# A cross-attention block: transposes in TensorE's prologue, butterfly weights by quarters, another queue order, and keys loaded by halves

**Profile.** How to read it: one execution, slowest core, us unless ns; L and a number is a source line. 1 busy time by engine, 2 the same in 40 slices (tenths; PEclk the granted TensorE clock), 3 DMA queues, 4 the chain that set the end, 5 groups by cost and what they waited for, 6 DMA issues and landing times.

```text
span 263.2 us, 9303 instructions
## 1 busy us (share of the span) xinstructions
PE 231.1 (88%) x3741; PEld 150.4 (57%) x3741; DVE 207.5 (79%) x400; ACT 187.5 (71%) x391; POOL 160.1 (61%) x235
## 2 busy tenths in 40 slices
PE   6848969989948999999899999999989999989772
PEld 4632625556714666667566665666656667655452
DVE  5867665989843978989699999989999998893440
ACT  2520124888934868888788997999879889999641
POOL 5486511599870899657976785897749579300100
PEclk9995577999985999999999999999999999999998
DMA  6678993699999999959992422699127960000001
GB/s 186 214 239 204 215 179 72 195 259 310 238 216 298 289 333 304 320 160 286 270 347 90 117 82 71 204 297 283 72 82 281 373 230 4 2 2 2 2 0 47
DMA packets 30204, 48.56 MB, mean 184 GB/s; under 512 B 5687, under 2 KB 21351, under 8 KB 29647
## 3 DMA queue, kind: packets, MB, share of 16 engines
q1 hardware_dynamic: 24847, 35.71, 47.7%
q0 software_dynamic: 2624, 9.44, 11.0%
q10 hardware_dynamic: 2688, 2.79, 4.2%
HBM read 34.29 MB, written 13.63 MB: 182 GB/s over the span
## 4 chain that ended last, share of the span: by engine, by line
PE 44%; DVE 16%; SPq 9%; issue 8%; ACT 8%; DMA 8%; POOL 5%; POOLq 0%; DVEq 0%
PE ps_o L1275 12%; DVE smax L886 9%; PE ps_c L1222 8%; PE ps_a L1237 6%; ACT probs L752 6%; SPq L365 6%; PE ps_a L1167 5%; DMA stage_w<-in_w_down 4%; PE ps_a L1159 4%; DMA kstack<-k_scratch 3%; DVE krest L873 1%; SPq L405 1%; POOL qrest L580 1%; POOL qf L579 1%; DMA k_scratch<-kparts 1%
## 5 line engine op out<-in xcount | busy, mean ns | idle before, releaser
L886 DVE TENSOR_REDUCE smax<-ps_c 128x1 f32<-128x512 f32 x256 | 160.0, 682 | 27.6 <-PE ps_c L1222 26.6
L752 ACT ACTIVATE probs<-ps_a 128x512 f32<-128x512 f32 x256 | 139.0, 599 | 23.7 <-PE ps_a L1237 21.0
L1222 PE MATMUL ps_c<-kstack,qstack 64*128 64x512 bf16 (+1 forms) x256 | 84.2, 402 | 13.0 <-DMA kstack<-k_scratch 4.9
L1275 PE MATMUL ps_o<-probs,vt 128*9 128x128 f32 x2048 | 81.4, 275 | 2.9 <-ACT probs L752 1.5
L1237 PE MATMUL ps_a<-qstack,kstack 64*128 64x128 bf16 (+1 forms) x928 | 74.7, 219 | 1.0 <-DVE krest L873 0.8
L1275 PEld LDWEIGHTS ps_o<-probs,vt 128*9 128x9 f32 x2048 | 43.6, 90 | 25.8 <-ACT probs L752 8.8
L1222 PEld LDWEIGHTS ps_c<-kstack,qstack 64*128 64x128 bf16 (+1 forms) x256 | 23.4, 94 | 49.6 <-issue 28.5
L1237 PEld LDWEIGHTS ps_a<-qstack,kstack 52*128 52x128 bf16 (+1 forms) x928 | 50.5, 94 | 1.9 <-DVE krest L873 1.4
L529 POOL CAST kparts<-krest 128x512 bf16<-128x512 f32 x12 | 7.3, 612 | 29.4 <-DVE krest L873 29.4
L536 POOL TENSOR_TENSOR kparts<-krest,kparts 128x512 bf16<-128x512 f32 x16 | 18.5, 1158 | 5.2 <-DVE kparts L878 4.2
L557 POOL TENSOR_TENSOR t_rstd<-t_mom,neg_half 128x1 f32<-128x1 f32 x8 | 4.5, 565 | 25.0 <-DVE t_mom L945 24.8
(11 more groups left out here) (140 smaller groups left out, 252.8 us busy)
## 6 DMA issues: line engine op xcount, KB each, us to landing
kstack<-k_scratch SPq DMA_DIRECT2D x21, 448.0 KB, 9.1
k_scratch<-kparts SPq DMA_DIRECT2D x72, 128.0 KB, 4.3
stage_w<-in_w_up POOLq DMA_DIRECT2D x9, 512.0 KB, 7.4
stage_w<-in_w_down POOLq DMA_DIRECT2D x9, 512.0 KB, 6.1
ctxT<-in_ctxT SPq DMA_DIRECT2D x16, 256.0 KB, 7.5
kstack<-in_mask SPq DMA_DIRECT2D x4, 1024.0 KB, 10.8
kstack<-k_scratch SPq DMA_DIRECT2D x3, 416.0 KB
k_first<-kparts ACTq DMA_DIRECT2D x4, 256.0 KB, 2.7
```

What stands on the lines that cost most here:

```text
L752: nc.scalar.activation(probs[:, n % PROBS, e, h, :], ring(("key", n, e, h)), ACT.Exp).then_inc(p_ready[h], 1)
L886: nc.vector.tensor_reduce(smax[:, g % 2, e, h, c:c + 1], ps_c[:, n % 3, :], AX.X, ALU.max).then_inc(a_max, 1)
L1222: nc.tensor.matmul(ps_c[:, n % 3, :], qstack[at, p, S * b:S * b + S], kstack[at, b % 2, p, 512 * c:512 * c + 512], start=True, stop=True). ...
L1275: ins = nc.tensor.matmul(ps_o[32 * j:32 * j + DK + 1, 0:S], vt[:, b % VT, 4 * c + t, 4 * z + j, :], probs[:, n % PROBS, e, h, 128 * t:128 ...
```

**Old kernel.**

| what | before |
|---|---|
| time, median of 3 (lowest to highest) | 270.05 us (266.71 to 271.63) |
| the profiled execution: its time, its span | 265.06 us, 263.2 us |
| busy: TensorE, VectorE, ScalarE, GpSimd | 88%, 79%, 71%, 61% |
| granted TensorE clock, mean | 0.945 |
| traffic | 48.56 MB, mean 184 GB/s |
| chain that ended last: TensorE, VectorE, SyncE's queue, ScalarE, DMA, GpSimd | 44%, 16%, 9%, 8%, 8%, 5% |

**Computes.**

```python
x = x + xattn(layernorm(x), ctx, ctx, mask)   # softmax(q k^T / sqrt(8)) v, then Wo
x = x + attn(layernorm(x))                    # one head of 128 over the 128 rows
# ffn: 128 -> 512, butterfly of 9 stages, gelu, butterfly of 9 stages, 512 -> 128
h = layernorm(x) @ W_exp + b_exp
h = butterfly(h, up_weights, 512)
h = gelu(h + up_bias, approximate=False)
h = butterfly(h, down_weights, 512)
x = x + h @ W_con + b_con + down_bias
```

**Modification.**

- TensorE: 70 instead of 28 filling transposes before the first score tile (FILL), and 6 (HOLD) behind each of the prologue's score pairs that no other work follows.
- Butterfly weights: the seven stages of small stride come as four quarters, one for 32 partitions each, all seven in one load; the two of large stride as before, in one load. The host lays the factors out contiguously. In the low stages W_exp and W_con lie with four rows and a quarter of the columns on a partition, so each passes once through `y_scratch` between its low and its high stages. Stages are spread over groups and places by a new QUOTA.
- Queue: key loads of groups 2 and 3 of batch 0 move wholly from ScalarE's queue to SyncE's; the query stores, the context loads, the block weights, the saved queries and W_exp change places.
- Keys: `get_k` loads each pair by halves of 1024 keys, with a semaphore for each half; the first group of batch 1 issues its first half after chunk 1, ahead of chunks 2 and 3.

```diff
-        stage_w = sb("stage_w", [128, 2, 2 * HID])
+        stage_w = sb("stage_w", [128, HIGH, 2 * HID])
...
-        WARM, FILL, KEEP = 24, 28, 12
+        WARM, FILL, HOLD, KEEP = 24, 70, 6, 12
...
-        QUOTA = (0, 2, 1, 2, 1, 2, 1, 2, 1, 2, 1, 2, 1, 2, 0, 0)
+        QUOTA = ((0, 0, 0), (0, 0, 1), (0, 0, 1), (0, 0, 2), (0, 0, 2), (0, 0, 1), (0, 0, 1), (0, 0, 1), (0, 0, 1), (0, 0, 2), (0, 0, 1), (0, 0, 2), (0, 0, 2), (0, 0, 2), (0, 0, 1), (0, 0, 0))
...
+        def get_half(eng, b, z, half):
+
+            if (z, half) == (0, 0):
+                eng.wait_ge(ones_out, 16 * (b if b < 2 else B - 1))
             if z == 0:
-                eng.wait_ge(ones_out, 16 * (b if b < 2 else B - 1))
-                for c in range(CHUNKS):
+                for c in range(2 * half, 2 * half + 2):
                     eng.wait_ge(k_out[c], 32 + 96 * b)
             mem = k_scratch[b].rearrange("h r k -> (h r) k")
+            keys = slice(KEYS // 2 * half, KEYS // 2 * (half + 1))
+            landed = (k_in, k_in_rest)[half][b % 2][z]
             for p in (2 * z, 2 * z + 1):
                 rows = PAIR_ROWS if p < PAIRS - 1 else 2 * MEM_ROWS
-                eng.dma_start(kstack[SLOT_ROW[0]:SLOT_ROW[0] + rows, b % 2, p, :],
-                              mem[2 * MEM_ROWS * p:2 * MEM_ROWS * p + rows, :]).then_inc(done, 16)
+                eng.dma_start(kstack[SLOT_ROW[0]:SLOT_ROW[0] + rows, b % 2, p, keys],
+                              mem[2 * MEM_ROWS * p:2 * MEM_ROWS * p + rows, keys]).then_inc(landed, 16)
...
-            get_k_first(sp, 2, 0, CHUNKS, k_in[0][2], (0,))
-            get_k_first(sp, 3, 0, CHUNKS, k_in[0][3], (0,))
-            put_ones(sp, 1)
-            put_chunk(1, 0)
-            for c in range(2):
-                load_ctx(2, c)
+            get_k_first(sp, 2, 0, CHUNKS, k_in[0][2])
             put_q(sp, 1, 0, 3)
             put_q(sp, 1, 4, 2)
             put_q(sp, 1, 3, 1)
+            for c in range(2):
+                load_ctx(2, c)
+            get_k_first(sp, 3, 0, CHUNKS, k_in[0][3])
+            put_ones(sp, 1)
+            put_chunk(1, 0)
+            get_q(sp, 1, (0, 1), 0, PAIRS, q_in[1])
+            put_chunk(1, 1)
+            load_ctx(2, 2)
+            get_half(sp, 1, 0, 0)
+            put_chunk(1, 2)
             sp.dma_start(block_y[:, 0, :], b_exp.rearrange("o (p c) -> (o p) c", p=BLOCKS)).then_inc(in_block, 16)
             sp.dma_start(block_w[:], w_block).then_inc(in_block, 16)
             sp.dma_start(q_full, qf[:]).then_inc(q_saved, 16)
-            sp.dma_start(up_y[:, 0, :], w_exp).then_inc(in_block, 16)
-            put_chunk(1, 1)
-            load_ctx(2, 2)
-            put_chunk(1, 2)
             put_chunk(1, 3)
-            get_q(sp, 1, (0, 1), 0, PAIRS, q_in[1])
-            get_k(sp, 1, 0, k_in[1][0])
+            get_half(sp, 1, 0, 1)
             load_ctx(2, 3)
-            get_k(sp, 1, 1, k_in[1][1])
+            get_k(sp, 1, 1)
+            sp.dma_start(up_y[:, 0, :], w_exp).then_inc(in_up, 16)
...
+            def load_low(turn):
+
+                size = LOW * HID // 2
+                gp.dma_start(stage_w[:].rearrange("p a w -> p (a w)")[:, 0:size],
+                             w_low[turn].rearrange("q s w -> q (s w)").unsqueeze(0).broadcast_to([D // HB, HB, size])).then_inc(in_low, 16)
+
+            def load_high(turn):
+                gp.dma_start(stage_w[:].rearrange("p s w -> p (s w)"), w_high[turn].rearrange("s w -> (s w)").partition_broadcast(128)).then_inc(in_high, 16)
...
+            def stage(n):
+
+                up = n < STAGES
+                y = up_y if up else down_y
+                order = n if up else n - STAGES
+                low = order < LOW if up else order >= HIGH
+                at = order if up == low else order - (LOW if up else HIGH)
+                s = 2 ** (n if up else 2 * STAGES - 1 - n)
+                rows = HB if low else 1
+                size = HID // rows
+                weights = stage_w[:].rearrange("p a w -> p (a w)")[:, 2 * size * at:2 * size * (at + 1)]
+                shape = [128, rows, size // (2 * s), 2, s]
+                w0, w1 = (weights[:, size * e:size * e + size].rearrange("p (n i s) -> p n i s", i=2, s=s).unsqueeze(1).broadcast_to(shape)
+                          for e in range(2))
+                yr = y[:, n % 2, :].rearrange("p (r n i s) -> p r n i s", r=rows, i=2, s=s)
+                first, second = (yr[:, :, :, e:e + 1, :].broadcast_to(shape) for e in range(2))
+                va, vb = (t[:].rearrange("p (r n i s) -> p r n i s", r=rows, i=2, s=s) for t in (bf_a, bf_b))
                 link(nc.gpsimd.tensor_tensor(va, w0, first, ALU.mult), wait=False)
                 link(nc.gpsimd.tensor_tensor(vb, w1, second, ALU.mult))
-                added = nc.gpsimd.tensor_tensor(y[:, (turn + 1) % 2, :], a, b, ALU.add)
-                if done is None:
-                    link(added)
+                nc.gpsimd.tensor_tensor(y[:, (n + 1) % 2, :], bf_a[:], bf_b[:], ALU.add).then_inc(stage_done, 1)
+
+            def save_y(n):
+
+                up = n == LOW
+                y = (up_y if up else down_y)[:, n % 2, :]
+                gp.wait_ge(stage_done, n)
+                if up:
+                    gp.dma_start(y_scratch[0].rearrange("q (r e) l -> r q (e l)", e=HB), y).then_inc(y_saved, 16)
+                    load_high(0)
                 else:
-                    added.then_inc(done, 1)
-                    if turn + 2 < 2 * STAGES:
-                        load_stage(turn + 2)
+                    gp.dma_start(y_scratch[1].rearrange("q d l -> d q l"), y.rearrange("p (q l) -> p q l", q=HB)).then_inc(y_saved, 16)
+                    load_low(1)
...
             get_q(act_e, 0, (1,), 2, PAIRS, q_in[0])
             get_k_first(act_e, 1, 0, CHUNKS, k_in[0][1], (1,))
             take_xn(1)
-            get_k_first(act_e, 2, 0, CHUNKS, k_in[0][2], (1,))
-            get_k_first(act_e, 3, 0, CHUNKS, k_in[0][3], (1,))
...
                         pe.wait_ge(*k_loaded(b, z))
                         if (b, z) == (1, 0):
                             pe.wait_ge(q_in[1], 32)
+                    elif c == 2 and b >= 1:
+                        pe.wait_ge(k_in_rest[b % 2][z], 32 * ((b + 1) // 2))
...
                         put(("prep", 1, "k", 0), K1_BANK)
+                    else:
+                        keep_clock(HOLD, ps_a[:, 3, 0:64])
```

More of the change, by code:

```diff
@@ L30, with perceiver_block @@
 PAIR_ROWS = 128 - SLOT_ROW[0]
-def perceiver_block(nc, x, ctxT_in, mask, w_q, w_k, w_kh, w_v, w_o, a_wqT, a_wkT, a_wvT, w_exp, b_exp, w_up, w_block, w_row,
-                    up_bias, w_down, w_conT, bias_cols, bias_rows, out, q_scratch, k_first, k_scratch, q_full, row_scratch):
+def perceiver_block(nc, x, ctxT_in, mask, w_q, w_k, w_kh, w_v, w_o, a_wqT, a_wkT, a_wvT, w_exp, b_exp, w_low, w_high,
+                    w_block, w_row, up_bias, w_conT, bias_cols, bias_rows, out, q_scratch, k_first, k_scratch, q_full, row_scratch,
+                    y_scratch):
     B, S, D = x.shape
@@ L45, in perceiver_block @@
     HB = HID // 128
-    STAGES = w_up.shape[0]
+    LOW, HIGH = w_low.shape[2], w_high.shape[1]
+    STAGES = LOW + HIGH
     VT = 3
@@ L151, in perceiver_block @@
         in_block, in_ffn, in_row, row_out = sem("in_block"), sem("in_ffn"), sem("in_row"), sem("row_out")
-        in_stage = [sem("in_stage0"), sem("in_stage1")]
+        in_up, in_low, in_high, y_saved, y_back = map(sem, ("in_up", "in_low", "in_high", "y_saved", "y_back"))
         q_out = [sem("q_out0"), sem("q_out1")]
@@ L158, in perceiver_block @@
         k_in = [[sem(f"k_in{i}{z}") for z in range(QUADS)] for i in range(2)]
+        k_in_rest = [[sem(f"k_in_rest{i}{z}") for z in range(QUADS)] for i in range(2)]
         zeros_ready = [sem("zeros_ready0"), sem("zeros_ready1")]
@@ L321, in perceiver_block @@
         PIECES = [("blocks", 0)] + [("stage", n) for n in range(STAGES)] + [("row", 0)] + [("stage", n) for n in range(STAGES, 2 * STAGES)]
-        QUOTA = (0, 2, 1, 2, 1, 2, 1, 2, 1, 2, 1, 2, 1, 2, 0, 0)
+        QUOTA = ((0, 0, 0), (0, 0, 1), (0, 0, 1), (0, 0, 2), (0, 0, 2), (0, 0, 1), (0, 0, 1), (0, 0, 1), (0, 0, 1), (0, 0, 2), (0, 0, 1), (0, 0, 2), (0, 0, 2), (0, 0, 2), (0, 0, 1), (0, 0, 0))
         pieces_of, at_piece = [], 0
[L324 to L327, removed]
+        for quotas in QUOTA:
+            pieces_of.append([])
+            for quota in quotas:
+                pieces_of[-1].append(PIECES[at_piece:at_piece + quota])
+                at_piece += quota
+        assert at_piece == len(PIECES)
         def masked(eng):
@@ L365, in put_k, with get_k @@
                     eng.dma_start(k_scratch[b, :, DK * s:DK * s + DK, sl], kparts[:, 2 - part, sl]).then_inc(k_out[c], 16)
-        def get_k(eng, b, z, done):
+        def get_half(eng, b, z, half):
+            if (z, half) == (0, 0):
+                eng.wait_ge(ones_out, 16 * (b if b < 2 else B - 1))
             if z == 0:
```

(107 more changed lines are left out.)

**Predicted.** The prediction took two stretches to run below the kernel's later pace, the prologue (VectorE's maxima its floor, 16.6 us) and the start of batch 1, behind a late key load: 270.05 - 4.5 - 4.5 = 261 us, range 254 to 267.

**After the run.** Faster: a run takes 5.2% less time than it did.

The changed kernel takes 258.53 us (median of 10 runs, 252.96 to 260.11) against 269.81 us before (median of 10, 266.71 to 272.59). The ratio is 0.948, 95% interval 0.940 to 0.956: faster by about 5%. The interval compares the faster runs of either kernel, and the profiled execution of the changed kernel is not one of those: it took 259.18 us (span 257.4), while the one of before took 265.06 (span 263.2), so these two traces differ by only 5.8 us.

What follows compares the result with a forecast made beforehand.

Steps and rivals of the forecast that it cites:

- The gap at the start of batch 1: Start of batch 1: the late key load's gap with its slow clock costs 4.9 us; loading half the keys earlier gains 4.5.
- The prologue: From 15 to 45 us: extra transposes keep TensorE's clock up, speeding value blocks and projections; counted as 4.5 us gained.
- the thin stretch: Prologue, after the first score tile: low-work stretch that, with the idle gap before that tile, the extra transposes fill.
- The butterfly off the path: GpSimd's butterfly: its shorter traffic lies off the path; no gain counted.
- The rival, GpSimd held up by the round trips through scratch: In-order GpSimd blocks on two round trips, delaying score tiles' maxima: costs 16 us against 9 gained, 277 us; slower 0.07.

**Why the prediction was right, and where its reasons were not.**

**The main cause: the new order of SyncE's queue.** The kernel before with that order (four key loads moved to it from ScalarE's queue) and the half loads, old transposes and old butterfly weights, and the butterfly stages spread about as early as before, took 254.49 us against 266.79 us (ratio 0.956, 0.950 to 0.963); the whole change has 0.948 (0.940 to 0.956). The trace of that run leads the one of the kernel before by 3.7 us at the start of the main loop and by 10.6 us behind the start of batch 1, and 10.5 us are left at the last exponential. The two other parts alone give nothing in time: the transposes 1.007 (1.000 to 1.013), the quarter weights 1.002 (0.997 to 1.006).

261 us was forecast, as 4.5 us from the prologue and 4.5 us from the start of batch 1, and 258.53 us measured. That it came so close is in part luck: in the traced execution the first part gave 4.0 us and the second 6.9, and 6.3 us of lead were lost again in the main loop, for which the prediction had no term.

**The gap at the start of batch 1, counted at 4.5 us: right cause, too small.** The prediction said that the key load hung behind a long chain of issues on SyncE's queue, and that the new order would land it in time. That is so: TensorE's 4.9 us wait for it is gone. A wave is four heads by 512 keys, and the wait falls between waves 8 and 10; in every trace with the new order the kernel gains 6.5 to 6.9 us between the starts of waves 8 and 12. The prediction had sized the gap by the exponentials missing between 70 and 82 us; the clock fell to half at 77.5 us and stayed there until 84.3, and waves 10 and 11 behind the gap were slow too (8.8 us for the two, against 7.05 after). The halves got credit that they didn't earn: with whole loads in the new order wave 12 started at 78.30 us, with halves at 78.09.

**The prologue, counted at 4.5 us: right size, cause right only in part.** The prediction gave it to the transposes, which keep TensorE's clock up. The main loop did start 4.0 us earlier, but the transposes alone moved it by 1.55 us, and the queue order, with the old transposes and the old weights, by 3.7 to 4.6 us in three traces. The step that failed was to read the thin stretch as one in which TensorE had too little to do. In its middle it waited for data, which the chain of the kernel before shows as (start us, us, what)

```profile
34.19 1.76 issue
35.95 1.54 PE ps_o L1167 x8
```

The wait has no name there, but the third context chunk of batch 1, which those eight matmuls read, landed at 35.86 us. TensorE then fell from full to half clock at 36.5 us and stayed at it until 43.3. With the transposes alone the chunk still landed at 34.68 us, and the clock fell at 36.2 us until 43.1. In the new order ScalarE's queue no longer issues four key loads beside those context transfers (22.6 to 24.8 us in the kernel before), and SyncE issues the last four only from 30.0 to 31.6 us on, behind the query stores; the chunk landed between 31.2 and 33.9 us. That these moved loads are what made room for it is read from the order of issues and was not run by itself.

The Trainium skill (TensorE: Matmul & The Clock Gate, "What's actually happening") says that the throttled state is the default and that activity releases it. The fall behind the 1.76 us stop agrees with that; the 23.9 us at half clock of the changed kernel without its transposes, in which TensorE was busy for 11.00 of the 12 us from 20 to 32 us, do not follow from it so plainly.

**What the transposes are worth in time stays open.** For the clock they count: the changed kernel without them was at half clock until 44.5 us and started its main loop at 43.55 us, 3.25 us later than with them, and its mean granted clock was 0.950 to 0.953 in all four executions, against 0.968 to 0.990 with them. Yet the new order with the old weights saw the clock back at full by 33.5 us in three traces without them; why these differ is not shown. In time, the changed kernel without them has the ratio 0.962 (0.956 to 0.968) and with them 0.948 (0.940 to 0.956), but by the medians 0.960 and 0.958. The traces show where a lead goes: the one with them is 3.7 us ahead at wave 12 and 2.8 us behind at wave 44. Only the two traces with the added transposes have stops of over 2 us in that part of the main loop (2.45 and 2.18 us; 2.58 us with the transposes alone, where the whole lead of 4.8 us was lost), and none of the six without them has one of over 1.6 us. So the transposes may bring on later what takes their gain away; that is a coincidence in two traces, not shown by a run.

**The butterfly off the path: right for the change alone, not for a late spread.** The quarter weights alone changed nothing, as forecast. But the change also spreads the butterfly stages over the groups so that more of them come late. With that spread, the new queue order and the old weights, GpSimd waited 9.95 us for one stage's weights and cost a 4.3 us gap before a score tile at 208 us (260.61 us against 267.83); with whole key loads in place of the halves the gap was 4.5 us. With the stages put earlier the gap went away. The changed kernel, with the late stages and the quarter weights, has no such gap. So, as far as these runs show, the quarters pay only for the spread that came with them.

**The rival, GpSimd held up by the round trips through scratch, did not come.** GpSimd's waits for them are 1.9 us in all, and TensorE's for its maxima 1.6 us.

**What to carry to other kernels.**

A low clock beside a thin stretch need not be cured by filling it: look in the thin stretch for one late transfer. Here one stopped the engine, and the clock fell behind the stop with the filling (36.2 us) as without it (36.5 us). Where one queue issues everything in order, count what stands ahead of the load that is needed next; moving it up was worth some 4% here, and splitting it on top of that moved wave 12 by 0.2 us. A helper engine that runs in order is off the path only as long as its own waits end before its next small duty.

**What the runs showed of the hardware.**

TensorE stopped for 2.45 us at 164.79 us and for 2.18 us at 173.40 us in the changed kernel, and no releaser is named. In the first stop all other engines but ScalarE went idle too, with the DMA engines full (busy time by windows: stretch and its length, busy us and instructions of TensorE, its weight loads, VectorE, ScalarE, GpSimd, then clock, DMA share, GB/s):

```profile
164.79:167.24 2.45, 0.01 (x1) 0.02 (x1) 0.00 (x0) 0.61 (x3) 0.00 (x0) 1.00 1.02 259
173.40:175.60 2.20, 0.02 (x4) 0.01 (x4) 1.03 (x2) 0.63 (x2) 1.98 (x6) 1.00 0.06 18
```

The second one falls in the middle of 16 matmuls that wait for nothing between them (start us, us, engine, line, shapes, count, idle before):

```profile
173.01 0.39 PE L1354 MATMUL ps_o<-probs,vt 128*9 128x128 f32 x5
175.58 0.61 PE L1354 MATMUL ps_o<-probs,vt 128*9 128x128 f32 x11 [2.18 <-issue]
```

In the trace a packet of the queue that loads instructions starts at 164.7 us and another at 173.0 us, each just ahead of a stop (DMA queues of the changed kernel from 164.6 to 164.9 us; packets, MB, share of 16 engines):

```profile
q8 instruction: 1, 0.02, 26.4%
```

So TensorE may have run out of instructions. In the first stop their load could have been queued behind the key loads; in the second the DMA engines are nearly idle (share 0.06), so full engines do not explain that one. This is read from the coincidence only, not shown by a run, and such packets pass without a stop elsewhere. The Trainium skill (Runtime: NRT & Kernel Launch, "Instruction fetch mechanics") says that a sequencer fetches its instructions by its own DMA queue, in blocks of 16 KiB, and that the cost is mostly hidden. The 31 packets of 0.51 MB that the profile before has on that queue agree with the size; the stops, if they are its, were not hidden.

Together with 1.7 us for the half clock behind the second (176.3 to 179.7 us; an estimate, half of that time) they account for the 6.3 us of lead lost between wave 38 and wave 44. That is also about what this execution (259.18 us) is above the fastest run (252.96), but whether that run had no stops is not on record. The kernel before with the added transposes alone had a stop of 2.58 us in the same part of the loop, 0.2 us behind such a packet and with the DMA engines full (share 1.06); the trace of the kernel before has none of over 1 us there, and the five others have none of over 1.6 us there.
